# The last sequence of a four-layer scan and attention kernel, packed behind and beside the one before it

**Profiler page.** How to read it: one execution, slowest core, us unless ns; L and a number is a source line. 1 busy time by engine, 2 the same in 40 slices (tenths; PEclk the granted TensorE clock), 3 DMA queues, 4 the chain that set the end, 5 groups by cost and what they waited for, 6 DMA issues and landing times.

```text
span 3438.0 us, 63772 instructions
## 1 busy us (share of the span) xinstructions
PE 3071.5 (89%) x21758; PEld 2542.2 (74%) x21758; DVE 2680.5 (78%) x3450; ACT 2874.9 (84%) x6603; POOL 2668.5 (78%) x3086
## 2 busy tenths in 40 slices
PE   7577788999999999999999999999999999897875
PEld 3466677878787888878787878888887878774643
DVE  0376798979798989889797989898897979792631
ACT  1577889899999999999999999999999899883622
POOL 0296999989898988989898989888898979890600
PEclk8798999999999999999999999999999999997966
DMA  4122222222222222222222322222222222220100
GB/s 166 44 71 64 74 82 72 85 64 84 66 84 67 82 70 70 84 63 87 64 85 62 87 66 83 70 73 79 66 87 64 81 64 73 64 73 14 44 0 8
DMA packets 132289, 239.67 MB, mean 70 GB/s; under 512 B 15198, under 2 KB 30878, under 8 KB 131567
## 3 DMA queue, kind: packets, MB, share of 16 engines
q1 hardware_dynamic: 131968, 235.59, 22.6%
HBM read 230.45 MB, written 5.08 MB: 69 GB/s over the span
## 4 chain that ended last, share of the span: by engine, by line
PE 56%; ACT 16%; DVE 11%; POOL 8%; issue 6%; DMA 0%; POOLq 0%; DVEq 0%; ACTq 0%; SPq 0%
PE ps_b L933 12%; PE ps_y L961 12%; PE ps_v L1137 6%; ACT decay L999 5%; POOL g L1053 5%; DVE hst L1038 5%; PE ps_x L1649 4%; PE ps_x L1143 3%; ACT dbut L1009 3%; PE ps_x L1624 3%; PE ps_x L1137 3%; POOL dbut L1018 2%; PE ps_v L1143 2%; PE ps_x L1659 2%; PE ps_v L1188 2%
## 5 line engine op out<-in xcount | busy, mean ns | idle before, releaser
L1053 POOL TENSOR_TENSOR g<-hst,c_bc 128x512 f32<-128x512 f32 x1536 | 1972.4, 1284 | 375.9 <-PE ps_y L961 281.9
L1038 DVE TENSOR_TENSOR_SCAN hst<-decay,ps_b 128x512 f32<-128x512 f32 x1536 | 1820.4, 1209 | 305.7 <-PE ps_b L933 143.0
L999 ACT ACTIVATE decay<-delta,acoef 128x256 f32<-128x256 f32 x3072 | 1379.6, 499 | 25.3 <-DVE hst L1038 24.6
L933 PE MATMUL ps_b<-ident,dbut 128*128 128x128 f32 x6144 | 937.2, 275 | 135.4 <-DVE hst L1038 57.0
L961 PE MATMUL ps_y<-ident,g 128*128 128x128 f32 x6144 | 937.1, 275 | 29.8 <-ACT u L1344 14.8
L1018 POOL TENSOR_SCALAR dbut<-dut,bcm 128x256 f32<-128x256 f32 x1536 | 769.0, 501 | 201.0 <-ACT dut L1245 201.0
L933 PEld LDWEIGHTS ps_b<-ident,dbut 128*128 128x128 f32 x6144 | 700.9, 141 | 212.7 <-issue 117.5
L961 PEld LDWEIGHTS ps_y<-ident,g 128*128 128x128 f32 x6144 | 728.0, 141 | 151.5 <-issue 42.8
L1009 ACT ACTIVATE dbut<-dut,bcm 128x256 f32<-128x256 f32 x1536 | 768.6, 501 | 17.8 <-PE ps_b L933 14.7
L1649 PE MATMUL ps_x<-qT,kT 32*128 32x256 f32 x1024 | 158.4, 430 | 20.9 <-ACT pT L1702 19.3
L1702 ACT ACTIVATE pT<-ps_x 128x1024 f32<-128x1024 f32 x128 | 129.3, 1010 | 51.4 <-PE ps_x L1659 49.2
(11 more groups left out here) (195 smaller groups left out, 3703.6 us busy)
## 6 DMA issues: line engine op xcount, KB each, us to landing
c_bc<-c_rows SPq DMA_DIRECT2D x768, 256.0 KB, 3.1
ada_w<-in_ada_w_dram SPq DMA_DIRECT2D x1, 5120.0 KB
weights<-in_weights_dram SPq DMA_DIRECT2D x1, 4320.0 KB, 34.1
x<-in_x_dram SPq DMA_DIRECT2D x16, 256.0 KB, 4.0
rows_bc<-mod_rows SPq DMA_DIRECT2D x16, 256.0 KB, 3.9
gate<-mod_rows SPq DMA_DIRECT2D x32, 128.0 KB, 4.0
out_dram<-x SPq DMA_DIRECT2D x16, 256.0 KB, 2.2
wc<-in_wc_dram SPq DMA_DIRECT2D x1, 2048.0 KB, 21.1
```

Of the source, the lines that this page charges most:

```text
L933: last = nc.tensor.matmul(ps_b[:, u % 2, e * T + t * P:e * T + (t + 1) * P], dbut[:, u % NDBU, t, e * P:(e + 1) * P], ident[:, :], is_tran ...
L999: last = nc.scalar.activation(decay[:, u % (DA_AHEAD + 2), e, :], delta[s][:, eb, :], ACT.Exp, scale=acoef[:, s, eb, n:n + 1])
L1038: nc.vector.tensor_tensor_scan(line(hst[:, u % NHST, :, :].rearrange("p e t -> p (e t)")), line(decay[:, u % (DA_AHEAD + 2), :, :].rearran ...
L1053: nc.gpsimd.tensor_tensor(g[:, u % NG, :, :], hst[:, u % NHST, :, :], c_bc[:, k % NCB * CHUNK + n % CHUNK, :].unsqueeze(1) .broadcast_to([ ...
```

**Starting point.**

| what | value |
|---|---|
| time, median of 3 (lowest, highest) | 3442.08 us (3438.44 to 3446.45) |
| profiled execution: its time, its span | 3439.72 us, 3438.0 us |
| PE busy | 3071.5 us (89%) |
| ACT busy | 2874.9 us (84%) |
| DVE busy | 2680.5 us (78%) |
| POOL busy | 2668.5 us (78%) |

**Computes.**

```python
# layers 0 and 1: the scan, E = 512 channels, N = 16 states
dbc = u @ Wdbc.T;  dlt, Bm, Cm = split(dbc)
delta = softplus(dlt @ Wdt.T + bdt)
h = exp(delta * A) * h + delta * Bm * u        # for each of 256 tokens
y = sum_n(h * Cm) + u * Dp
# layer 0: x + gate * ((silu(mx) * z1 + silu(mx) * z2) @ Wf.T + bf + skip)
# layer 1: x + gate * (gather, conv, scan, y * silu(z), @ W_out, gather back)
# layer 2
att = softmax(q @ k.T + mask);  y = att @ v
x = x + silu(norm(y) * (1 + scale) + shift) @ out_w + out_b
# layer 3
q = softmax(q over the head);  k = softmax(k over the tokens)
y = q @ (k.T @ v);  x = x + silu(norm(y) * (1 + scale) + shift) @ W_out + b_out
```

**Change tried.** Layer 1 of sequence 15 uses layer 0's buffers (`slot`, `du_of`, `gate_of`), its units follow 4 ticks after period 15, and its input pieces stand in that period. Its layer 2 uses a second set of buffers, cut from `dbut` and `decay`, and the banks `ps_b` and `ps_v` (`late`). Layer 3 gets `xt_l3` and `xn_l3` of its own, `maskrow` its own rows, and some waits on other sequences go. The ticks of side pieces are set anew: by 1 to 15 in the common table, and by much in periods 15 to 18.

```diff
-LEAD, SCAN_AT, DRAIN = 112, 64, 112
+LEAD, SCAN_AT, DRAIN = 112, 4, 40
+Attention = namedtuple("Attention", "pair pv xt q k v y")
@@ SPECIAL, periods 15 to 18 (those of PE, some pieces)
     15: {
         "l0_post": {
-            "PE": (43, 46, 74, 76, 79, 82, 82, 84),
+            "PE": (34, 35, 66, 67, 67, 67, 67, 69),
     16: {
         "l1_in": {
-            "PE": (6, 6, 10, 10, 16, 17, 22, 22, 25, 26, 28),
+            "PE": (-24, -24, -23, -23, -19, -19, -14, -14, -13, -13, -9),
         "prep2": {
-            "PE": (28, 31, 32, 34, 38, 43, 45, 46),
+            "PE": (-9, -9, -8, -7, -5, -4, -2, -1),
         "l2a": {
-            "PE": (49, 50, 51, 52, 53, 59, 59, 61, 63, 67, 70, 72, 75, 81, 84, 89, 95),
+            "PE": (42, 43, 44, 44, 45, 45, 45, 45, 45, 45, 45, 45, 45, 45, 45, 45, 45),
         "l2b": {
-            "PE": (2, 4, 11, 13, 13, 19, 19, 24, 24, 28, 30, 31, 34, 34, 35, 38, 39, 40, 42),
+            "PE": (-25, -23, -22, -20, -20, -18, -18, -13, -12, -6, -4, -3, 1, 1, 3, 3, 5, 7, 9),
     17: {
         "l2a": {
-            "PE": (49, 50, 51, 52, 53, 59, 59, 61, 63, 67, 70, 72, 75, 81, 84, 89, 95),
+            "PE": (5, 6, 6, 6, 6, 7, 7, 8, 9, 10, 11, 12, 13, 14, 15, 16, 16),
         "l2b": {
-            "PE": (2, 4, 11, 13, 13, 19, 19, 24, 24, 28, 30, 31, 34, 34, 35, 38, 39, 40, 42),
+            "PE": (5, 6, 7, 8, 8, 9, 10, 11, 12, 13, 14, 15, 16, 17, 17, 17, 17, 17, 17),
...
-        maskrow = gate1
-        oT = xt_x
+        maskrow = sb("maskrow", [P, T])
+        usual = Attention(ps_x, (ps_x, 2), xt_x, qT, kT, v2, yv)
+        late = Attention(ps_b, (ps_v, B_), dbut[:, 0, :, :], decay[:, 0:2, :, :].rearrange("p a e t -> p (a e) t"),
+                         decay[:, 2:4, :, :].rearrange("p a e t -> p (a e) t"),
+                         dbut[:, 2:4, :, :].rearrange("p a t n -> p (a t n)")[:, 0:TB * H2 * (DH2 + 1)]
+                         .rearrange("p (t h l) -> p t h l", t=TB, h=H2), dbut[:, 1, :, :])
+        xt_l3 = sb("xt_l3", [P, DB, T])
+        xn_l3 = sb("xn_l3", [P, TB, D])
-        q3T, k3T = xt_a, xn_a
+        q3T, k3T = xt_l3, xn_l3
+        def slot(b, s):
+            return 0 if s == 2 and b == LAST - 1 else s
+        def du_of(b, s):
+            if s == 2 and b == LAST - 1:
+                return dut[1][:, :, :].rearrange("p t (h n) -> p (t h) n", n=T)
+            return du
+        def gate_of(b):
+            return act_x if b == LAST - 1 else act_z
+        def attention(b):
+            return late if b == LAST - 1 else usual
@@ prep_tensor (the other engines alike)
-            bk = bank(ps_v, v)
+            bk, i, du = bank(ps_v, v), slot(b, s), du_of(b, s)
-                    last = nc.tensor.matmul(bk[0:DBC, 0:T], w["wdbc2"][:, k, :], u_s[s][:, k, :], start=(k == 0),
+                    last = nc.tensor.matmul(bk[0:DBC, 0:T], w["wdbc2"][:, k, :], u_s[i][:, k, :], start=(k == 0),
@@ take_y
                 if s == 1 and hh == 0:
                     after(act, b - 2, "yb_full_1", 2)
-                    after(act, b - 1, "conv_done", (CT - 1) * EB)
                 if s == 2:
                     after(act, b + 1, "yb_full_0", hh + 1)
+                    if b == LAST - 1:
+                        after(act, b - 1, "yb_full_1", hh + 1)
@@ l2b_tensor
-                        last = nc.tensor.matmul(bank(ps_x, j % 2, 2)[:, j // 2, :], kT[r:r + LANE, hb, m * P:(m + 1) * P],
-                                                qT[r:r + LANE, hb, :], start=True, stop=True)
+                        last = nc.tensor.matmul(bank(a.pair, j % 2, 2)[:, j // 2, :], a.k[r:r + LANE, hb, m * P:(m + 1) * P],
+                                                a.q[r:r + LANE, hb, :], start=True, stop=True)
@@ l1_post_vector
-                dve.wait_ge(S["conv_silu"], nth("conv_silu", b, 1))
+                dve.wait_ge(S["conv_silu"], nth("conv_silu", b if b < LAST - 2 else LAST - 1, 1))
@@ l1_post_sync
-            after(sp, b - 2, "k_sub", 1)
+            after(sp, b - 1, "res_1", 1)
@@ l3_sync
-            after(sp, b + 1, "res_1", 1)
-        TICKS = BASE[LAST + 2] + 4 * DRAIN
+        TICKS = BASE[LAST + 2] + 12 * DRAIN
```

More of the change, by code:

```diff
@@ L1 @@
+from collections import namedtuple
 from contextlib import ExitStack
@@ L111 @@
+        "ACT": (52, 54, 55, 55, 57, 64, 64, 64, 68, 70, 71, 74),
+        "DVE": (59, 65, 67),
+        "SP": (55, 295),
     },
     "prep1": {
[L113 to L116, removed]
+        "PE": (46, 48, 66, 69, 78, 92, 95, 96),
+        "ACT": (61, 67, 72, 72, 76, 79, 80, 80, 95, 95, 95, 96),
+        "DVE": (78, 82, 90),
+        "SP": (101, 130),
     },
     "l0_mx": {
-        "PE": (88, 90, 92, 93, 96),
@@ L120 @@
-        "ACT": (92, 94, 145),
+        "PE": (88, 90, 93, 94, 96),
+        "ACT": (94, 95, 139),
     },
     "l0_post": {
-        "PE": (43, 46, 75, 76, 80, 82, 83, 86),
-        "DVE": (46, 76, 85),
+        "PE": (43, 45, 75, 76, 80, 82, 83, 88),
+        "DVE": (45, 77, 85),
     },
     "l1_post": {
[L127 to L130, removed]
+        "PE": (0, 2, 5, 5, 6, 6, 7, 9, 12),
+        "ACT": (7,),
+        "DVE": (2, 5, 11),
@@ L140 @@
-        "DVE": (38, 42, 43),
-        "SP": (52, 125),
+        "PE": (31, 32, 33, 34, 39, 43, 44, 46),
+        "ACT": (32, 34, 36, 36, 39, 41, 41, 41, 44, 44, 44, 45),
+        "DVE": (40, 42, 43),
+        "SP": (51, 119),
     },
     "l2a": {
[L144 to L147, removed]
+        "PE": (48, 49, 50, 53, 56, 57, 59, 61, 63, 66, 70, 72, 75, 84, 91, 93, 95),
@@ L148 @@
+        "ACT": (46, 48, 55, 61),
+        "DVE": (46, 48, 58, 60, 63, 64, 70, 72, 74, 83, 87, 93, 95, 97),
+        "SP": (-20, 62),
     },
     "l2b": {
-        "PE": (4, 7, 12, 13, 15, 19, 21, 22, 22, 26, 32, 32, 34, 34, 36, 36, 38, 39, 39),
-        "ACT": (7, 14, 20, 23, 25, 26, 32, 35, 38, 39),
-        "DVE": (29, 40),
+        "PE": (4, 8, 13, 14, 15, 20, 21, 22, 22, 27, 32, 32, 34, 34, 36, 38, 40, 41, 42),
+        "ACT": (8, 15, 19, 23, 25, 26, 32, 35, 40, 41),
+        "DVE": (32, 42),
@@ L159 @@
     "l3": {
[L160 to L163, removed]
+        "PE": (52, 54, 54, 55, 55, 64, 66, 68, 71, 72, 74),
+        "ACT": (47, 53, 61, 63, 67, 70, 72, 79),
+        "DVE": (46, 50, 55, 57, 66, 73, 74, 76, 78, 81, 91),
+        "SP": (25, 64, 100, 321),
     },
     "l3_tail": {
-        "PE": (85, 86, 87, 99),
+        "PE": (84, 86, 88, 97),
         "ACT": (86,),
@@ L336 @@
         "l0_post": {
-            "PE": (43, 46, 74, 76, 79, 82, 82, 84),
-            "DVE": (45, 76, 84),
+            "PE": (34, 35, 66, 67, 67, 67, 67, 69),
+            "DVE": (35, 67, 69),
         },
         "l1_post": {
[L341 to L344, removed]
+            "PE": (0, 4, 7, 7, 7, 7, 8, 9, 14),
+            "ACT": (10,),
+            "DVE": (2, 7, 13),
+            "SP": (0, 1),
@@ L367 @@
+            "DVE": (25, 34),
         },
         "l2_tail": {
-            "PE": (43, 43, 43, 44),
-            "ACT": (42, 43),
-            "DVE": (42, 43, 45),
+            "PE": (38, 41, 41, 42),
+            "ACT": (34, 40),
+            "DVE": (34, 36, 42),
         },
         "l3": {
[L374 to L377, removed]
+            "PE": (44, 47, 48, 50, 50, 51, 51, 52, 53, 55, 56),
@@ L378 @@
+            "ACT": (43, 45, 49, 53, 54, 55, 56, 60),
+            "DVE": (43, 44, 49, 52, 52, 53, 57, 58, 58, 59, 65),
+            "SP": (1, 3, 65, 65),
         },
         "l3_tail": {
-            "PE": (84, 87, 89, 90),
-            "ACT": (87,),
+            "PE": (60, 63, 63, 64),
+            "ACT": (63,),
         },
@@ L416 @@
-            "DVE": (42, 43, 45),
+            "PE": (11, 14, 14, 16),
+            "ACT": (9, 13),
+            "DVE": (8, 10, 16),
         },
         "l3": {
[L419 to L422, removed]
+            "PE": (19, 23, 23, 25, 25, 28, 28, 30, 32, 33, 36),
+            "ACT": (17, 21, 26, 28, 31, 33, 36, 36),
@@ L423 @@
+            "DVE": (16, 18, 25, 27, 27, 28, 35, 35, 35, 35, 36),
+            "SP": (-31, -29, 34, 35),
         },
         "l3_tail": {
-            "PE": (84, 87, 89, 90),
-            "ACT": (87,),
+            "PE": (39, 40, 40, 41),
+            "ACT": (38,),
         },
@@ L430 @@
         "l1_post": {
[L431 to L434, removed]
+            "PE": (0, 1, 2, 2, 2, 2, 3, 3, 4),
+            "ACT": (-2,),
+            "DVE": (-4, -3, -3),
+            "SP": (-7, -6),
         },
         "l2a": {
[L437 to L440, removed]
+            "PE": (5, 6, 6, 6, 6, 7, 7, 8, 9, 10, 11, 12, 13, 14, 15, 16, 16),
+            "ACT": (-1, 0, 0, 1),
+            "DVE": (-2, -2, -2, -2, -2, -2, -2, -2, -2, -1, -1, -1, -1, -1),
+            "SP": (-5, -5),
         },
         "l2b": {
-            "PE": (2, 4, 11, 13, 13, 19, 19, 24, 24, 28, 30, 31, 34, 34, 35, 38, 39, 40, 42),
-            "ACT": (3, 14, 17, 23, 27, 27, 32, 36, 39, 40),
-            "DVE": (31, 42),
+            "PE": (5, 6, 7, 8, 8, 9, 10, 11, 12, 13, 14, 15, 16, 17, 17, 17, 17, 17, 17),
```

(98 more changed lines are left out.)

186 lines of the change are left out of this document (93 added, 93 removed).

**Predicted.** PE bounds the steady stretch (busy 179 of 190 us); in the last 343 us one sequence's chain waits for itself at low clock. 3442 - 92 + 35 - 36 = 3349, less a few: 3345 us, range 3305 to 3385 (8 in 10).

**Effect.** New time over old: 0.9824, so faster.

The changed kernel takes 3382.53 us (median of 4 runs, 3378.17 to 3382.95) against 3444.26 us for the kernel before in the same comparison (4 runs). The ratio is 0.9824, with a 95% interval of 0.9811 to 0.9838: 61.7 us or 1.8% less, a change that is clear of the noise and smaller than 2%. The profiled execution has a span of 3381.1 us, 56.9 us less than the 3438.0 us of before.

The account below looks back on a forecast made before the run.

Parts of the forecast that it names:

- The gap and its price: Before the last sequence's layer-1 units: 92 us go, steady stretch and last scans end about 35 us later.
- The tail behind the last unit: After the last scan: l2b of sequences 14 and 15 interleave and fill each other's waits, 188 us become about 152.
- The steady stretch: Earlier periods: a few us less from layer 3's own buffers and dropped waits; shifted places add or take 10 us.
- The case in which it would have been slower: Packed stretch: last sequence's preparation misses its place, every engine waits, 92 us come back; about 3455 us, chance 0.03.

**Why the prediction came true, and which of its steps missed.**

**Main cause.** The last sequence's layer-1 units had waited 97.6 us for their input: its layer-1 input and preparation stood behind period 15, and no scan ran meanwhile. The change lets that work run among the units of period 15, so the wait is 9.6 us. Period 15 pays for it with 216.8 us in place of 183.8, and the last units keep their length (53.3 and 52.4 us). So they end 58.8 us earlier (the last one starts at 3184.4 us, not at 3243.2), and the whole kernel takes 61.7 us less, at 3382.53 us. With the old order of the tail put back and all the new buffers kept, the kernel took 3436.14 us, the gap was 98.1 us again, and the ratio to the kernel before was 0.9982: the order makes the gain, not the buffers by themselves. The order has a second part, behind the last unit. There the last sequence's attention scores run between the pieces of the exponentials of the one before it; with the two put one after the other, the kernel took 3413.85 us, so half of the gain hangs on that interleaving too.

**The gap and its price: right in size, in part by luck.** The forecast took 92 us away, charged 35 us for the work put among the units, and expected the last scan to end near 3190 us, where it had ended near 3250. Period 15 took 33.0 us more and the gap 88.0 less; the last scan starts at 3184.4 us. The reason given for the price held: PE is busy 192.1 of the 216.8 us, where it had been busy 167.5 of 183.8, so three quarters of the added time are PE work (24.6 of 33.0 us). But the forecast put all the work of the gap ahead of the last scan. The gap had held 73.6 us of PE work and still holds 8.7; period 15 took 24.6 more and the last units 3.8 less (41.3 against 45.1), while the stretch behind the last unit has 17.4 us more (144.8 against 127.5). A part of what the gap held was pushed behind the last unit and is missing from that price.

**The tail behind the last unit: wrong, and this is the step that failed.** The forecast said that the 188 us behind the last scan become about 152, because `l2b` (exponentials and product with v) of the second-to-last sequence, 14, and `l2b` of the last one, 15, run interleaved. From the start of the last unit to the end it measured 194.8 us before and 196.7 after. The two `l2b` are not interleaved: they start at 3241.3 and 3292.0 us, the second when the first is done. What the change puts between the pieces of `l2b` of sequence 14 is `l2a` (scores and their maxima) of sequence 15. And the content of the stretch was taken as given, which it was not:

| stretch | before, us | after, us | difference |
|---|---|---|---|
| start of the last unit to `l2b` of sequence 14 | 4.7 | 56.9 | +52.2 |
| from there to `l2b` of sequence 15 | 105.1 | 50.7 | -54.4 |
| from there to the end | 85.0 | 89.1 | +4.1 |

- The first line is displaced work. In the kernel before, the end of layer 1 (`l1_post`) of sequence 14 and the projections of its `l2a` had run in the gap, and its score groups under the last 32 units (from 3185.7 to 3229.2 us). Now the rest of `l1_post` and the whole of `l2a` stand behind the units; the score groups alone take 28.5 us (3212.5 to 3241.0). With seven of the eight score groups left out, the changed kernel took 3357.26 us, 25 us less, and the kernel before 3440.87 us, no change (ratio 0.9996, 0.9983 to 1.0009). The other half of this line no run took away. The forecast had the ticks of `l2a` before it (from 49 to 95 they had gone to 42 to 45, behind the units' end at 36) and read of it only that two `l2a` would collide. They don't: the second one starts at 3243 us, when the first is done.
- The second line is the pairing, with another partner than the forecast named. With `l2a` of sequence 15 put behind `l2b` of sequence 14, the kernel took 3413.85 us, 31 us more; the two stages took 42 and 40 us in turn and 50 us interleaved. The other 23 us are read from the traces alone: in the kernel before, the end of layer 2 and layer 3 of sequence 14 ran between the two `l2b`, and now they stand beside and behind the second.
- The third line is the last sequence's own chain. Its `l2b` takes 3.5 us less, and what follows takes longer: from the end of its `l2b` to the end of the kernel it took 51 us before (3387 to 3438) and takes 58.6 now (3322.5 to 3381.1). DVE has the last addition of the other sequence's layer 3 ahead of it, at 3339.42 us, while its own input was ready at 3332.3: it starts 7.8 us after that. This was read from the trace alone, and no run changed it.

The clock is part of the price of standing alone. The stage before the lone score groups had a granted clock of 1.00 with PE busy 24.9 of 28.1 us; the score groups had 0.56, between the two levels of 1.2 and 2.4 GHz and near the lower, with PE busy 17.2 of 28.5. The eight matmuls of the first group took 1.15 us and those of the last six groups 2.10 us, with 1.24 us of DVE behind each. At the first group's pace the eight groups would take some 20 us, an estimate from these figures, where they took 25.8. So the clock accounts for about 6 us, and the turn-taking for the rest. The fall of the clock agrees with the Trainium skill, "TensorE: Matmul & The Clock Gate", Part 1: the slow state is the default, and activity releases it.

**The steady stretch.** The forecast gave it "a few us" and an uncertainty of 10. From unit 256 to unit 1312, eleven periods, it took 2058.5 us where it had taken 2073.5, about 1.4 us less in a period. Every trace with the new common ticks has 2057.5 to 2058.5 us there and both with the old ones 2073.5 or 2073.6, so this gain is real. Most of it is lost again on either side. From unit 64 to unit 256 it took 8.9 us more (363.5 against 354.6 us; 356.6 to 365.5 in the traces with the new ticks, 354.6 and 356.4 with the old ones, so that part varies), and from unit 1312 to unit 1408 3.0 us more. Which of the new ticks, the own buffers or the dropped waits gives the 1.4 us wasn't tried.

**The sum.** 2.9 less up to period 15, 33.0 more in it, 88.0 less in the gap, 0.9 less in the last units, 1.9 more behind them: 56.9 us less, the difference of the two spans. The forecast of 3345 us was 37.5 us too low. The missing tail (36 us forecast, none measured) is that difference, and the range of 3305 to 3385 us held the result by 2.5 us, because the range was wide and not because the tail was understood. The case in which it would have been slower did not arise: the last sequence's preparation found its place, and the wait for it is 9.6 us.

**Could the displaced piece go back under the units?** With `l1_post` and `l2a` of sequence 14 moved under the last 32 units, the kernel took 3378.77 us, no clear gain. The units took 75.5 us in place of 52.4, and `l2b` of sequence 14, whose input was ready at 3223.2 us, waited for `l1_post` of sequence 15 and started at 3235.1 us, only 6.2 us earlier than at 3241.3. In the kernel before, the score groups had stood under the units for nothing. The likely reason, read from the traces and not tested, is that the gap had taken the rest: it held 73.6 us of PE work, and here the units carry a part of it (the rest of `l2b`, the tail and layer 3 of sequence 13). So the gap was both wait and room for work, and closing it brings back less than its length, once in the period ahead of it and once behind it.

**What to carry to other kernels.**

When a gap is closed, list the work that ran in it and find the new place of every piece, by the new ticks; then add up both the stretch that receives it and the one into which it pushes other work. A stretch that is "made denser" must be costed with its new content, not with the old one: here the interleaving earned 31 us, and seven score groups that had cost nothing took 25 of them back. Name the two stages of a pair from the new ticks as well: the pair that the forecast had in mind never met. The price of a chain that alternates between two engines depends on its company: the same score groups cost nothing under scan units and 25 us alone.

**What the runs showed of the hardware that was not expected.**

- In a chain that alternates between PE and DVE and has no company the granted clock fell from 1.00 to 0.50 (0.56 over the 28.5 us, PE busy 17.2), though PE was never idle for more than 1.4 us at a time. Interleaving two such stages didn't bring the full clock back by itself: 0.67 with PE busy 42.0 of 50.0 us, and 0.85 with 29.4 of 33.0.
- Work placed under the last 32 units, which leave PE 11 us free of 52.4 (41.3 busy), lengthened them by 23 us for 22.1 us more of PE work (63.4 against 41.3). In this placement the free time between the units' own instructions took in nearly nothing; whether another placement could use it was not tried.
